# The fourth layernorm's row scaling in a MetaFormer layer, written by POOL instead of DVE

**Trace summary.** How to read it: one execution, slowest core, us unless ns; L and a number is a source line. 1 busy time by engine, 2 the same in 40 slices (tenths; PEclk the granted TensorE clock), 3 DMA queues, 4 the chain that set the end, 5 groups by cost and what they waited for, 6 DMA issues and landing times.

```text
span 1594.7 us, 23850 instructions
## 1 busy us (share of the span) xinstructions
PE 1421.9 (89%) x7064; PEld 935.5 (59%) x7064; DVE 1369.0 (86%) x2610; ACT 1212.7 (76%) x1715; POOL 1171.4 (73%) x1012
## 2 busy tenths in 40 slices
PE   3899999999999999999999999999999999996592
PEld 2666666666666666666666665666666666663262
DVE  4789999999999999999999999999999999886651
ACT  3688888888888888888888888888888888875120
POOL 5788877788787887778877787778877778734203
PEclk9999999999999999999999999999999999998697
DMA  2231111111111111111111111111111111004680
GB/s 79 91 148 53 41 53 53 39 53 39 53 53 39 53 39 53 53 39 53 40 54 53 39 53 39 53 53 39 53 40 53 49 43 53 28 27 164 222 353 27
DMA packets 24251, 104.36 MB, mean 65 GB/s; under 512 B 3088, under 2 KB 3088, under 8 KB 19984
## 3 DMA queue, kind: packets, MB, share of 16 engines
q1 hardware_dynamic: 23184, 101.72, 17.0%
q0 software_dynamic: 1024, 2.10, 0.5%
HBM read 69.21 MB, written 34.60 MB: 65 GB/s over the span
## 4 chain that ended last, share of the span: by engine, by line
DVE 47%; PE 36%; issue 8%; ACT 4%; POOL 2%; DMA 1%; DVEq 1%; SPq 0%; POOLq 0%; ACTq 0%
DVE work L617 12%; PE kv L888 11%; DVE work L608 9%; PE misc L863 9%; DVE work L689 7%; PE key L873 6%; DVE t_tok L679 5%; PE misc L932 4%; DVE stats L602 4%; DVE x_tok L629 4%; ACT logits L508 3%; DVE unit_index L683 3%; DVE unit_max L664 2%; PE key L1015 1%; PE misc L951 1%
## 5 line engine op out<-in xcount | busy, mean ns | idle before, releaser
L888 PE MATMUL kv<-hidden,constants 128*128 128x512 f32 x1024 | 498.2, 599 | 1.2 <-ACT hidden L455 1.2
L336 POOL TENSOR_TENSOR rstd<-var,minus_half 128x8 f32<-128x8 f32 x256 | 423.6, 1655 | 15.0
L332 POOL TENSOR_TENSOR var<-stats,eps_of_sums 128x8 f32<-128x8 f32 x256 | 163.0, 637 | 251.9 <-DVE stats L602 247.3
L450 ACT ACTIVATE hidden<-key,bias_key_recep 128x1024 f32<-128x1024 f32 x256 | 283.8, 1109 | 66.4 <-PE key L873 64.9
L455 ACT ACTIVATE hidden<-hidden 128x1024 f32<-128x1024 f32 x256 | 271.0, 1058 | 8.1
L863 PEld LDWEIGHTS misc<-ident,work 128*128 128x128 f32 x1536 | 175.6, 141 | 162.9 <-DVE work L608 93.4
L888 PEld LDWEIGHTS kv<-hidden,constants 128*128 128x128 f32 x1024 | 175.7, 189 | 160.4 <-issue 113.5
L863 PE MATMUL misc<-ident,work 128*128 128x128 f32 x1536 | 204.4, 276 | 67.9 <-DVE work L608 66.3
L617 DVE SCALAR_TENSOR_TENSOR work<-work 128x1024 f32<-128x1024 f32 x64 | 196.5, 3070 | 68.4 <-ACT logits L508 63.1
L873 PE MATMUL key<-y_chan_hi,w_key_recep_hi 128*128 128x512 f32 x512 | 218.6, 427 | 0.0
L459 ACT ACTIVATE z_tok<-t_tok,shift,rstd 128x128 f32<-128x128 f32 x512 | 209.1, 479 | 10.5 <-POOL shift L339 10.5
(11 more groups left out here) (162 smaller groups left out, 2062.1 us busy)
## 6 DMA issues: line engine op xcount, KB each, us to landing
x_tok<-x_dram SPq DMA_DIRECT2D x64, 512.0 KB, 3.3
out_dram<-x_tok SPq DMA_DIRECT2D x64, 512.0 KB, 2.7
expert_weights<-wff_dram SPq DMA_DIRECT2D x16, 1024.0 KB, 9.2
work<-wff_dram SPq DMA_DIRECT2D x8, 1024.0 KB, 11.9
hidden<-wff_dram SPq DMA_DIRECT2D x4, 1024.0 KB, 8.8
x_tok<-wff_dram SPq DMA_DIRECT2D x4, 1024.0 KB, 9.8
constants<-cst_dram SPq DMA_DIRECT2D x1, 1026.5 KB, 6.1
x_tok<-out_dram,rows POOLq DMA_INDIRECT x16, 2.5
```

Of the source, the lines that this page charges most:

```text
L336: tt(out=rs, in0=var, in1=g_half[:, :], op=ALU.pow).then_inc(s, 1)
L450: nc.scalar.activation(hid[:, ch, :], kps[ch % 2][:, :], ACT.Relu, bias=bias_kr[:, ch:ch + 1]).then_inc(relu_done, 1)
L888: last = mm(kv[:, h * HALF:(h + 1) * HALF], col("w_value")[:, ch * P:(ch + 1) * P], hid[:, ch, h * HALF:(h + 1) * HALF], start=(ch == 0), ...
```

**Old kernel.**

- time, median of 3 (lowest, highest): 1594.93 us (1594.66, 1596.73)
- profiled execution, its own time: 1596.52 us
- its span: 1594.7 us
- mean granted TensorE clock: 0.982
- PE busy: 1421.9 us (89%)
- DVE busy: 1369.0 us (86%)
- ACT busy: 1212.7 us (76%)
- POOL busy: 1171.4 us (73%)
- chain that ended last: DVE 47%, PE 36%, issue 8%, ACT 4%, POOL 2%

**Reference program.**

```python
t = _ln(t, ln0_g, ln0_b)                    # layernorms 0 and "before the block", folded into one
y1 = _ln(t, ln1_g, ln1_b)                   # 1
t = t + einsum(sigmoid(y1) * y1, W_out)
y2 = _ln(t, ln2_g, ln2_b)                   # 2
wht = einsum(y2, W_whiten)
k = square(relu(einsum(wht, W_key)))
kv = einsum(k, W_value)
r = sigmoid(einsum(wht, W_recep))
t = t + r * kv
...
logits = einsum(_ln_t(x), gate_w) + gate_b  # 3: x is x + both block outputs
probs = softmax(logits, axis=1)             # over tokens; the best 8 per expert are taken
```

**Change tried.** The scaling of `z3` leaves DVE's program, where it stood between the statistics of layernorms 1 and 0, and enters POOL's, after `ln(0, d)` and before `ln(2, f)`. It waits for the same reciprocal roots and for the same transposes of the tile before. `scale_rows` had one more use, which is written out in its place.

```diff
@@ POOL, step
                 if real(d):
                     ln(0, d)
+                if real(b):
+
+                    wait(pool, ln_steps[3], b, LN_STEPS[3])
+                    wait(pool, z3_turned, at(b, -1))
+                    nc.gpsimd.tensor_tensor(out=z3, in0=x1[:, b[0] % 2, :, :],
+                                            in1=rstd[3][:, :, None].to_broadcast([P, GROUPS, P]),
+                                            op=ALU.mult).then_inc(z_ready[3], 1)
                 if real(f):
                     ln(2, f)
@@ DVE
-            def scale_rows(n, dst, src, u):
-
-                wait(dve, ln_steps[n], u, LN_STEPS[n])
-                tt(dst, src, rstd[n][:, :, None].to_broadcast([P, GROUPS, P]),
-                   ALU.mult).then_inc(z_ready[n], 1)
-
@@ DVE, step
                     wait(dve, z2_turned, at(e, -1))
-                    scale_rows(2, z2, t1[:, :, :], e)
+                    wait(dve, ln_steps[2], e, LN_STEPS[2])
+                    tt(z2, t1[:, :, :], rstd[2][:, :, None].to_broadcast([P, GROUPS, P]), ALU.mult).then_inc(z_ready[2], 1)
...
-                if real(b):
-                    wait(dve, z3_turned, at(b, -1))
-                    scale_rows(3, z3, x1[:, b[0] % 2, :, :], b)
```

**After the run.** Change in run time: -3.2%.

The kernel takes 1544.87 us (median of 4, 1543.90 to 1545.35) against 1594.99 us before: 50.1 us less, ratio 0.9683, interval 0.9666 to 0.9700.

A forecast was written before the change was run, and what follows sets the result against it. No engine is full; a chain passing between engines sets the step of about 22.1 us, by whichever wait ends last. Saving 0.6 to 0.7 us over about 62 steps, some 40 us, gives 1555 us, range 1540 to 1585.

The forecast's parts named there:

- That silu ends 0.9 us earlier: DVE's silu, held by POOL's residual addition, was to end at 820.2 us instead of 821.09, the addition at about 819.1.
- That TensorE gets 0.34 us ahead of silu's matmuls, and VectorE's next rows come 0.7 us earlier: After silu: TensorE starts 0.34 us earlier, then is the limit; VectorE's rows, about 0.7 us earlier, lead to the z2 transposes.
- That z3 costs about 2.4 us on POOL and makes TensorE wait 0.2 to 0.4 us: z3's scaling in POOL's 3.02 us gap, sized by the residual addition's 2.39; TensorE's wait covered by 0.89 us of slack.
- That nothing waits in POOL's gap: Beside z3 on POOL, VectorE's operations read PSUM or are statistics, so no waiting was expected there.
- The sum: Over the whole loop: 0.6 to 0.7 us saved a step, over about 62 steps some 40 us.
- That a DVE operation within SBUF and a POOL operation do not run together: Across DVE and POOL: of two such operations, the later one waits for the earlier one's end.
- The way to the other side: Silu not released earlier, TensorE waits 0.9 us for z3 every step and uses up its slack: 1607 us; slower 0.11.
- The further loss of 0.2 us a step: On TensorE, in the slower case: some 0.2 us more lost after the wait for z3 uses up its slack.

**Why the prediction was right, and where sizes were off.**

The forecast was 1555 us, range 1540 to 1585, faster at 0.82. Measured were 1544.87 us, 50.1 us less instead of 40.

**The main cause, shown.** The time was lost in a chain of holds between DVE and POOL. DVE's scaling of z3 (1.22 us) kept a POOL addition of 8 elements a partition, 0.20 us by itself, waiting until it was over: 1.10 us. So POOL's residual addition came 0.9 us later, and DVE's silu, held until that addition's end, ended 0.9 us later. With the change silu's mean fell from 3134 to 2253 ns and the period of the loop from 22.13 to 21.24 us. With a scaling of the same size put back on DVE in the old place, into a tile that nobody reads, the kernel took 1601.36 us, although POOL kept z3. With 1.42 us of DVE statistics put there instead it took 1545.60 us. So it was neither DVE's amount of work nor who writes z3. With z3 left on DVE and only started 0.7 us later, beside POOL's power, the kernel took 1545.12 us, the whole gain without the move. And with z3 on DVE in its old place but the residual addition put ahead of the first layernorm's chain, it took 1533.58 us, although z3 and the 8-element addition were held longer than before: what costs is silu's wait for the residual addition.

The Trainium skill, "SBUF — State Buffer", section "SBUF: two separate sides", has the rule behind it: VectorE and GpSimd share a port pair as an exclusive lock, and where a VectorE instruction with two inputs in SBUF meets a GpSimd one that reads SBUF, the first one in keeps the pair for its whole instruction and the other waits. The large multiplications and additions of these traces agree: before, silu took 3.17 us where the residual addition had 2.1 us to go, against 1.20 us unheld, and the small addition 1.10 us instead of 0.20. POOL's power differs: DVE's scaling took 1.22 us inside a power of 1.64 us, as long as by itself, so here the measurement decides.

**That silu ends 0.9 us earlier: right.** From the start of the z2 transposes to silu's end it took 11.13 us before and 10.18 after.

**That TensorE gets 0.34 us ahead of silu's matmuls, and VectorE's next rows come 0.7 us earlier: mis-sized, both too small.** The matmuls start 0.50 us earlier after the z2 transposes (11.18 to 10.68 us) and take 1.95 us instead of 2.05. The idle time of 0.34 us counts from the end that the profile gives for the matmul before; with their input ready, they start 0.16 us ahead of that end. VectorE's update behind them ends 13.43 us after the z2 transposes instead of 14.38: the 0.95 us by which silu ends earlier passed on in full.

**That z3 costs about 2.4 us on POOL and makes TensorE wait 0.2 to 0.4 us: mis-sized.** It takes 1.90 us, and in a step of the loop TensorE hardly waits for it: 0.4 us for 57 tiles together. Only the last tile, behind the loop, has a wait of 4.79 us, and before it was 4.13 us there, for DVE's z3. The price came from the residual addition, which reads two full tiles; z3's second operand is one number for each group of 128, repeated.

**That nothing waits in POOL's gap: right.** DVE's operations beside z3 read PSUM or are statistics; the pair of additions took 1.28 us, as before, and the four statistics 1.43 against 1.42 us.

**The sum.** Forecast were 0.6 to 0.7 us a step over 62 steps; measured were 0.89 us over 59, 52.7 us. Nearly all is time that TensorE got back: its waits for z2 fell from 51.4 to 24.9 us and those ahead of silu's matmuls from 19.8 to 0, 46.3 us together, and silu's matmuls took 0.10 us less in each step, some 6 us.

**One sentence of the prediction said too much.** That a DVE operation within SBUF and a POOL operation do not run together held for POOL's additions and large multiplications, but not for its power. The sum didn't use the power, so this cost nothing.

**The way to the other side**, that silu isn't released earlier and TensorE waits for a late z3, fell at its first condition. With the scaling put back on DVE into a scratch tile that condition held: silu ended late again and POOL wrote z3. TensorE then waited 15.3 us for z3 over 57 tiles, 0.27 us a tile instead of the 0.9 us foretold, and the slack ahead of the z2 transposes took it: the period stayed at 22.11 us. So it is luck that its 1601 us lies near the 1607 foretold, as the excess over before lies at the loop's ends. The further loss of 0.2 us a step had no source in the prediction's own numbers either: a wait of 0.9 us just uses up a slack of 0.89.

**What to carry to other kernels.**

When two engines exclude each other for an instruction at a time, an operation that is itself off the critical path can set the time by what it delays: look in the timeline for small instructions with an odd duration (0.20 us that became 1.10) and for long ones that end just after another engine's. Then ask who stands behind the delayed one in its engine's order. Before moving work to another engine, try its place in the order: here two statistics moved ahead of z3 gave all that the other engine gave, and one addition moved ahead on POOL gave more.

**What the runs showed of the hardware.**

- POOL's power of 128x8 (1.64 us) held neither of the two DVE operations that met it: a 128x1024 multiplication ran inside it in 1.22 us, and silu, which began inside one, took 1.20 us. A POOL addition of the same 128x8, though, waited for the end of such a DVE operation (1.10 to 1.19 us instead of 0.20).
- DVE's statistics ran beside POOL's small addition without a change to either (1.42 us for four, 0.20 us).
- A 128x1024 multiplication on POOL whose second operand is one number for each group of 128 took 1.90 us; the residual addition, with two full operands, 2.37 us; a multiplication whose second operand is 128 numbers repeated for each group, 2.39 us. So the shorter time goes with the kind of operand, not with multiplying.
